# A transformer layer on eight cores: stages of the attention scores, the first MLP's residual, and the key-bias and value products in another order

**Profile.** How to read it: one execution, slowest core, us unless ns; L and a number is a source line. 1 busy time by engine, 2 the same in 40 slices (tenths; PEclk the granted TensorE clock), 3 DMA queues, 4 the chain that set the end, 5 groups by cost and what they waited for, 6 DMA issues and landing times.

```text
span 92.5 us, 1578 instructions; the slowest of 8 cores (89.8 to 92.5 us)
## 1 busy us (share of the span) xinstructions
PE 83.3 (90%) x573; PEld 66.4 (72%) x573; DVE 61.6 (67%) x161; ACT 54.0 (58%) x114; POOL 30.1 (33%) x49
## 2 busy tenths in 40 slices
PE   5947999999999998999998989999999997699960
PEld 1313579777878785999885669999898573499950
DVE  5368236999844486999997548858616747657670
ACT  6304278679992837986999757772423470276500
POOL 5841000946489631573553540001260004000000
PEclk9997599999999999999999999999999999999999
DMA  1478977999995000007988060000000000000003
GB/s 40 90 111 189 303 194 239 313 340 273 338 367 196 4 0 0 0 11 197 236 218 197 0 170 0 0 0 0 0 0 0 7 0 0 4 0 0 0 0 113
DMA packets 6007, 9.60 MB, mean 104 GB/s; under 512 B 752, under 2 KB 4080, under 8 KB 6000
## 3 DMA queue, kind: packets, MB, share of 16 engines
q1 hardware_dynamic: 5136, 7.15, 26.6%
q0 software_dynamic: 864, 2.36, 10.4%
HBM read 6.88 MB, written 0.26 MB: 77 GB/s over the span
## 4 chain that ended last, share of the span: by engine, by line
PE 59%; DVE 25%; DMA 4%; POOL 4%; issue 3%; ACT 1%; SPq 0%; DVEq 0%
PE bank L776 29%; DMA x_in<-in_x 4%; PE bank L858 3%; PE bank L869 3%; PE bank L1086 3%; POOL rstd L234 3%; PE bank L963 2%; DVE hn L632 2%; PE bank L850 2%; PE bank L845 2%; DVE up_raw L606 2%; PE bank L843 2%; PE bank L787 2%; DVE gate_raw L606 2%; DVE bnst L626 2%
## 5 line engine op out<-in xcount | busy, mean ns | idle before, releaser
L234 POOL TENSOR_TENSOR rstd<-mv,neg_half 128x1 f32<-128x1 f32 x8 | 4.6, 575 | 24.7 <-DVE mv L628 24.7
L702 DVE SCALAR_TENSOR_TENSOR probs<-bank,columns,probs 128x256 f32<-128x256 f32 x12 | 5.8, 482 | 5.3 <-ACT probs L456 5.0
L456 ACT ACTIVATE probs<-bank,columns 128x256 f32<-128x256 f32 x12 | 5.7, 474 | 5.2 <-PE bank L776 4.9
L782 PE MATMUL bank<-zeros_b 128*128 128x512 bf16 x21 | 7.5, 482 | 1.1 <-DVE zeros_b L492 1.1
L243 POOL TENSOR_TENSOR wfc_lo<-wfc_raw,wfc_hi 128x512 fp32r<-128x512 f32 x4 | 5.1, 1276 | 9.6 <-ACT wfc_hi L339 9.6
L564 DVE TENSOR_REDUCE m<-bank 128x2 f32<-128x512 f32 (+1 forms) x12 | 7.5, 680 | 0.2
L776 PE MATMUL bank<-wproj_raw,probs 128*128 128x256 f32 x32 | 7.4, 379 | 0.0
L349 ACT ACTIVATE probs<-bank 128x512 f32<-128x512 f32 x12 | 6.7, 597 | 0.4 <-PE bank L858 0.2
L776 PEld LDWEIGHTS bank<-wproj_raw,probs 128*128 128x128 f32 x32 | 5.9, 190 | 0.7
L776 PE MATMUL bank<-in_hi,gate_8bit 128*128 128x256 f32 x24 | 5.0, 288 | 0.9 <-DVE in_hi L669 0.9
L858 PE MATMUL bank<-mid_lo,kst 128*128 128x256 f32 x24 | 5.5, 321 | 0.1
(11 more groups left out here) (225 smaller groups left out, 237.5 us busy)
## 6 DMA issues: line engine op xcount, KB each, us to landing
wfc_raw<-in_wfc SPq DMA_DIRECT2D x1, 1024.0 KB, 8.2
wproj_raw<-in_wproj SPq DMA_DIRECT2D x1, 1024.0 KB, 18.1
gate_raw<-in_gate_w SPq DMA_DIRECT2D x1, 768.0 KB, 14.5
up_raw<-in_up_w SPq DMA_DIRECT2D x1, 768.0 KB, 16.1
down_raw<-in_down_w SPq DMA_DIRECT2D x1, 768.0 KB, 19.5
gate_raw<-gate_lift POOLq DMA_DIRECT2D x2, 384.0 KB, 3.5
up_raw<-up_lift POOLq DMA_DIRECT2D x2, 384.0 KB, 4.2
down_raw<-down_lift POOLq DMA_DIRECT2D x2, 384.0 KB, 3.5
```

The lines of the kernel that those rows point to most:

```text
L234: pool.tensor_tensor(dst, src, neg_half[:, 0:dst.shape[1]], ALU.pow).then_inc(E(ok), 1)
L456: act.activation(silu[:, t, :], banks[pairs[t % 3][0]][:, 0:S], ACT.Silu, scale=col["gate_scale"][:, t:t + 1]).then_inc(E("silu"), 1)
L702: dve.scalar_tensor_tensor(out=full[:, t, :], in0=banks[pairs[t % 3][1]][:, 0:S], scalar=col["up_scale"][:, t:t + 1], in1=silu[:, t, :], o ...
L782: pe.matmul(banks[b][:, :], zeros_b[:, :], zeros_b[:, :].unsqueeze(1).broadcast_to([P, 4, P]), start=True, stop=True)
```

**Timings so far.**

| what | before |
|---|---|
| measured time, median of 2 runs | 93.81 us (93.8 to 93.82) |
| profiled execution, its own time | 94.32 us |
| span of the slowest core (core 3) in it | 92.5 us; the eight cores 89.8 to 92.5 us |
| mean granted clock of TensorE, core 3 / core 0 | 0.982 / 1.000 |
| TensorE busy | 83.3 us (90%) |
| VectorE busy | 61.6 us (67%) |
| ScalarE busy | 54.0 us (58%) |
| GpSimd busy | 30.1 us (33%) |

**Reference program.**

```python
x = x + attn_a(layernorm(x))      # ln, q/k/v (16 heads, one key and value head), causal softmax, wo, + res;
                                  # ln, gelu(h @ wfc + bfc) @ wproj + bproj + res
x = x + ffn(layernorm(x))         # silu(gate) * up, down; weights rounded to 8 bits, scales
x = x + attn_b(layernorm(x))      # one head of width 256: softmax(q k / 16) v, output product, biases
x = x + ffn(layernorm(x))
```

**Change tried.** Scores of the first attention begin after three of the four selection products, and the fourth goes to bank 7 and is copied by ScalarE. VectorE makes its part of the first norm before the selection matrices, copies the last two turned maxima (before, one of them), and does so ahead of the weight rounding; half of the gate weights' rounding moves from the first MLP into the attention. Two of ScalarE's four roundings of the MLP's weights stand behind all exponentials. VectorE adds the first MLP's residual as it copies the banks out, in place of two TensorE products and two ScalarE copies. The key-bias product stands ahead of the first feed-forward instead of in the second attention, and the value products of that attention stand behind its scores.

```diff
-            pool.wait_ge(E("y"), 1)
+            pool.wait_ge(E("y"), HALVES)
...
-            wfc_low(2)
             pool.tensor_tensor(xb[:, :, :], x_in[:, :, :], row["bproj"].unsqueeze(1).broadcast_to([P, HALVES, H]),
                                ALU.add).then_inc(E("xb"), 1)
+            wfc_low(2)
...
             round_fc(0)
+            stack(3, 7)
+            maxima(0, 0, 2, 0)
             round_fc(1)
-            maxima(0, 0, 2, 0)
-            round_fc(2)
...
             maxima(4, 2, 2, 1)
-            exps(4, 5, 6)
-            maxima(5, 4, 2, 1)
-            exps(7)
-            exps(8, 9, 10, 11)
+            exps(4, 5, 6, 7, 8, 9, 10, 11)
+            round_fc(2)
+            round_fc(3)
             act.wait_ge(E("pv"), 3)
             act.activation(att_raw[1][:, 2 * P:], banks[7][:, 2 * P:], ACT.Copy).then_inc(E("raw1b"), 1)
-            round_fc(3)
...
-            def keep(i):
-
-                act.wait_ge(E(f"hn_{i}"), 3)
-                act.activation(cur2[:, i, :], banks[PROJ[i]][:, 0:H], ACT.Copy).then_inc(E("cur2"), 1)
...
             split(3, 1, 7)
-            keep(1)
             act.wait_ge(E("mqk"), 1)
             act.activation(mqk, blocks(banks[6][:, :], KT), ACT.Copy, scale=H ** -0.5).then_inc(E("mqk_kept"), 1)
+            act.wait_ge(E("key_bias_made"), 1)
+            act.activation(key_bias[:, :], banks[1][:, 0:H], ACT.Copy, scale=H ** -0.5).then_inc(E("key_bias"), 1)
...
             act.activation(shift[:, :], banks[0][:, 0:KT + 1], ACT.Copy, scale=H ** -0.5).then_inc(E("shift"), 1)
-            act.activation(key_bias[:, :], banks[0][:, H:2 * H], ACT.Copy, scale=H ** -0.5).then_inc(E("key_bias"), 1)
-            act.wait_ge(E("vw"), 1)
-            act.activation(vw[:, 0, :], banks[7][:, 0:H], ACT.Copy).then_inc(E("vw_act"), 1)
             act.wait_ge(E("shift"), 1)
...
                 act.wait_ge(E("nmb"), i + 1)
                 act.activation(pb[:, i, :], banks[(3, 0)[i]][:, 0:S], ACT.Exp, bias=nmb[:, i:i + 1],
                                accum_out=sumb[:, i:i + 1]).then_inc(E("pb"), 1)
-            act.wait_ge(E("pt"), 2)
...
-            for i in range(HALVES):
-                selections(i, *(((0, 2), (0, 1)), ((1,), (2,)))[i])
             dve.wait_ge(E("loaded_columns"), 16)
             dve.wait_ge(E("T_1"), 1)
             dve.tensor_scalar(in_full[:, 0, tokens(1)], banks[2][:, tile(0)], col["ln1_g"][:, 0:1], col["ln1_b"][:, 0:1],
                               ALU.mult, ALU.add).then_inc(E("in1_dve"), 1)
...
+            for i in range(HALVES):
+                selections(i, *(((0, 2), (0, 1)), ((1,), (2,)))[i])
+
+            def normalised_twice(i):
...
-            def stack(r, b):
-                dve.wait_ge(E("selq"), r + 1)
-                dve.tensor_copy(qst[0:STACK, 2 * r:2 * r + 2, :], blocks(banks[b][0:STACK, :], 2)).then_inc(E("qst_odd"), 1)
-
...
-            stack(1, 1)
-            stack(3, 5)
+            dve.wait_ge(E("selq"), 2)
+            dve.tensor_copy(qst[0:STACK, 2:4, :], blocks(banks[1][0:STACK, :], 2)).then_inc(E("qst_odd"), 1)
...
-            maxima(0)
-            maxima(1)
+            for s in range(4):
+                maxima(s)
             dve.wait_ge(E("vp"), 1)
             dve.tensor_copy(vaug[:, :, 0:HD], blocks(banks[7][:, 0:2 * HD], HALVES)).then_inc(E("v"), 1)
-            for s in range(2, 12):
+            for s in range(4, 12):
                 maxima(s)
+            turned_maxima(5, 4, 5)
+            turned_maxima(6, 6, 4)
+            dve.wait_ge(E("pv"), 1)
+            dve.tensor_copy(att_raw[0][:, :], banks[7][:, :]).then_inc(E("raw0"), 1)
...
             lifted("gate", 0)
-            turned_maxima(6, 6)
-            dve.wait_ge(E("pv"), 1)
-            dve.tensor_copy(att_raw[0][:, :], banks[7][:, :]).then_inc(E("raw0"), 1)
...
             normalise(1, 0, 4, 0, HEADS)
+            lifted("gate", 1)
             dve.wait_ge(E("pv"), 2)
...
-            for name, c in (("gate", 1), ("up", 0), ("up", 1), ("down", 0)):
+            lift_on("gate", 1)
+            for name, c in (("up", 0), ("up", 1), ("down", 0)):
                 lifted(name, c)
...
-            proj_out = [banks[b][:, 0:H] for b in PROJ]
-            dve.wait_ge(E("proj"), 1)
-            stats(3, 0, proj_out[0])
+            def first_mlp_sum(i):
+                dve.wait_ge(E("proj"), i + 1)
+                dve.wait_ge(E("base2"), 1)
+                dve.tensor_tensor(cur2[:, i, :], banks[PROJ[i]][:, 0:H], base2[:, i, :], ALU.add).then_inc(E("cur2"), 1)
+                dve.wait_ge(E("cur2"), i + 1)
+                stats(3, i, cur2[:, i, :])
+
+            first_mlp_sum(0)
             lifted("down", 1)
-            norm(3, 0, proj_out[0])
+            norm(3, 0, cur2[:, 0, :])
             lift_on("down", 1)
-            dve.wait_ge(E("proj"), 2)
-            stats(3, 1, proj_out[1])
-            norm(3, 1, proj_out[1])
+            first_mlp_sum(1)
             split_low(3, 0)
+            norm(3, 1, cur2[:, 1, :])
             split_second(3, 7, 5)
...
+            def key_bias_sum(i):
+
+                dve.wait_ge(E("key_bias"), 1)
+                dve.wait_ge(E(f"hn_{i}"), 4)
+                dve.scalar_tensor_tensor(out=products[:, i, :], in0=hn[:, i, :], scalar=1.0, in1=key_bias[:, :],
+                                         op0=ALU.mult, op1=ALU.mult, accum_out=of_token[:, i:i + 1])\
...
+            key_bias_sum(0)
             norm(4, 1, cur3[:, 1, :])
...
+            key_bias_sum(1)
+            dve.wait_ge(E("shift"), 1)
...
-            dve.wait_ge(E("vw"), 2)
-            dve.tensor_copy(vw[:, 1, :], banks[1][:, 0:H]).then_inc(E("vw_dve"), 1)
-            dve.wait_ge(E("pt"), 1)
-            dve.tensor_copy(pb_t[:, :, tokens(0)], blocks(banks[4][:, 0:H], KT)).then_inc(E("pb_dve"), 1)
+            dve.wait_ge(E("vw"), 1)
+            dve.tensor_copy(vw[:, 0, :], banks[7][:, 0:H]).then_inc(E("vw_dve"), 1)
+            for i in range(HALVES):
+                dve.wait_ge(E("pt"), i + 1)
+                dve.tensor_copy(pb_t[:, :, tokens(i)], blocks(banks[(4, 2)[i]][:, 0:H], KT)).then_inc(E("pb_t"), 1)
...
-            for r, b in enumerate((0, 1, 2, 5)):
-                select(r, b)
+            for r in range(3):
+                select(r, r)
             pe.wait_ge(E("masks"), 1)
             pe.wait_ge(E("kst"), 1)
-            pe.wait_ge(E("v_t"), 1)
             scores(0)
+            select(3, 7)
             scores(1)
             scores(2)
+            pe.wait_ge(E("max"), 1)
+            turn_maxima(0, 0, 2)
+            scores(3)
+            pe.wait_ge(E("v_t"), 1)
...
+            pe.wait_ge(E("max"), 12)
+            turn_maxima(1, 6, 2, b=4)
...
+            pe.wait_ge(E("m_dve"), 1)
             pe.wait_ge(E("exp"), 6)
...
-            pe.wait_ge(E("max"), 12)
-            turn_maxima(1, 6, 2)
...
+
...
+            pe.wait_ge(E("attn"), 1)
+            turn(5, attn[:, 0, :]).then_inc(E("ts0"), 1)
             pe.wait_ge(E("raw"), 1)
...
-            pe.wait_ge(E("attn"), 1)
-            turn(5, attn[:, 0, :]).then_inc(E("ts0"), 1)
...
             pe.wait_ge(E("wqk"), 2)
             for c in range(3):
                 project(0, c)
-            pe.wait_ge(E("base2"), 1)
-            residual(PROJ[0], base2, 0, False)
             project(0, 3).then_inc(E("proj"), 1)
             for c in range(3):
                 project(1, c)
-            residual(PROJ[1], base2, 1, False)
             pe.wait_ge(E("hn_0"), 3)
             turn(0, hn[:, 0, :]).then_inc(E("T_0"), 1)
...
+            def key_bias_product(k):
+                return pe.matmul(banks[1][:, 0:H], b[:, KT + k:KT + k + 1].broadcast_to([P, P]), wqk[:, k, :],
+                                 start=(k == 0), stop=(k == 1))
+
+            pe.wait_ge(E("cur2"), 1)
+            key_bias_product(0)
             pe.wait_ge(E("hn_1"), 3)
             turn_apart(7, 5, hn[:, 1, :]).then_inc(E("T_1"), 1)
-            warm(4, 1)
+            key_bias_product(1).then_inc(E("key_bias_made"), 1)
...
-            def values_out(i):
-                accumulate([(banks[(7, 1)[i]][:, 0:H], in_full[:, k, tokens(i)], wvo[:, k, :]) for k in range(KT)])\
-                    .then_inc(E("vw"), 1)
-
             query_bias(0)
             pe.wait_ge(E("hn_0"), 4)
             turn(4, hn[:, 0, :]).then_inc(E("T_0"), 1)
             query_bias(1)
-            pe.wait_ge(E("wvo_kept"), 1)
-            pe.wait_ge(E("in4_0"), 1)
-            values_out(0)
             accumulate([(banks[0][:, KT:KT + 1], b[:, k:k + 1].broadcast_to([P, P]), b[:, KT + k:KT + k + 1])
-                        for k in range(KT)])
+                        for k in range(KT)]).then_inc(E("z"), 1)
+            warm(1, 2)
             pe.wait_ge(E("hn_1"), 4)
             turn_apart(2, 3, hn[:, 1, :]).then_inc(E("T_1"), 1)
...
+            def values_out(i, k):
+                return pe.matmul(banks[(7, 1)[i]][:, 0:H], in_full[:, k, tokens(i)], wvo[:, k, :], start=(k == 0), stop=(k == 1))
+
```

(96 more changed lines are left out.)

**Estimate beforehand.** The prediction took short chains between TensorE and VectorE to bound the kernel where the change acts; gains of 0.7 + 0.45 + 0.85 = 2.0 us turn 93.81 into about 91.8 us, 8 times in 10 between 90.6 and 93.0.

**After the run.** Run time went up by 3.8%.

| | before | changed |
|---|---|---|
| measured time, median (lowest to highest) | 94.31 us (93.4 to 101.97, 10 runs) | 97.81 us (96.84 to 100.52, 11 runs) |
| span of the slowest core in the profile | 92.5 us | 96.0 us |
| span of the fastest core in the profile | 89.8 us | 92.7 us |
| TensorE / VectorE / GpSimd busy, slowest core | 83.3 / 61.6 / 30.1 us | 84.3 / 66.7 / 31.9 us |

The ratio is 1.0381, with a 95% interval of 1.0329 to 1.0432. Medians and spreads in this document count every execution, while ratios and intervals leave out the slow ones, in which one die ran over 1% longer at a lower granted clock or the time lay over 1.5% above the kernel's fastest.

The account below looks back on a forecast made before the run.

Parts of the forecast that it names:

- gains of 0.7, 0.45 and 0.85 us: Gains booked for the first attention, the first MLP and the second attention, in this order; their sum is 2.0 us.
- The moved gate rounding: First attention: about 0.9 us of rounding ahead of the second half's copy takes some gain back; 0.7 us booked.
- the forecast's way to the other side: TensorE's clock drops in a new gap on the slowest core, rounding delays the second half: 94.2 us, no own chance.
- The first MLP: VectorE has about 0.9 us less before the first half's norm, the new eviction costs 0.4 us; 0.45 us gain booked.
- The first scores start 0.5 us earlier: First attention: with three selections ahead and VectorE's second stack copy gone, the first reduction starts about 0.5 us earlier.
- an earlier turn of the last maxima: First attention, near the end: two shifted scores wait for a turned maximum; turning it earlier removes about 0.5 us.
- The second attention gains 0.85 us: Product after the last norm starts 1.0 us earlier; value products overrun the exponentials' wait by about 0.15 us; 0.85 us booked.

Follow-up runs that it names:

- the kernel with both places mended: Changed kernel with the second gate half's rounding back in the first MLP and GpSimd's bias addition held until the norm is done: 95.21 us, ratio 1.0152.

**Why the prediction was wrong.**

**The cause.** The change made the kernel 3.8% slower (97.81 against 94.31 us) because it put VectorE operations on the critical path at moments when GpSimd was working. There one norm took 1.72 instead of 0.41 us, and the two operations that round the second half of the gate weights took 2.31 instead of 0.91 us. Each collision cost 1.3 us: with GpSimd's work held back beside the rounding, the fastest core took 91.4 us instead of 92.7, and with its addition held back beside the norm, the way from that norm to the end of the feed-forward took 9.95 us instead of 11.24. With the rounding moved back and the addition held, the kernel took 95.21 us where the one before took 94.42 (ratio 1.0152, 0.9954 to 1.035), and a core at full clock took 90.1 us, against 92.7 changed and 89.8 before.

**The forecast was 91.8 us, faster.** It booked gains of 0.7, 0.45 and 0.85 us. On cores at full clock the changed kernel loses 2.1 us by the first norm behind the first attention and 0.9 us from there to the end of the first feed-forward, gains 0.6 us from there to the second attention's first reduction, and loses 0.4 us in the last feed-forward. This adds up to 2.8 of the 2.9 us. The steps of the forecast:

- *The moved gate rounding costs about 0.9 us and takes back some of a gain in the first attention, which leaves 0.7 us.* This failed most. 0.9 us is what the two operations take without company (0.55 and 0.36 us, measured with GpSimd's subtractions held back). Beside them they took 1.01 and 1.30 us, and those of the first half, moved behind another copy, 1.38 and 1.33 us. The second half's copy came at 29.00 us instead of 26.29. The warning stood in the trace of before, core 0, where one of these operations took 1.65 us beside a GpSimd addition, and 0.55 us elsewhere:

```profile
35.27 2.09 POOL L279 TENSOR_TENSOR xb<-xb,base 128x512 f32<-128x512 f32 x1 [2.96 <-ACT base L380]
36.12 1.65 DVE L584 TENSOR_SCALAR gate_lift<-gate_raw 128x768 int16<-128x768 int16 x1
```

- *TensorE's clock may drop in a new gap, and the time is then 94.2 us.* This was the forecast's way to the other side, and 3.6 us too low. The clock did drop behind the new gap on two of eight cores (0.50 from 31 to 34 us), and a core lost 1.5 us by it. Three kernels have the 2.1 us gap: the changed one, and the changed one with only the GpSimd addition held or only the first MLP's residual put back. In their traces the clock fell at 29 to 32 us on 8 of 24 cores, in the traces of the five kernels without it on none of 40 (on one of these it fell at 34 us). So the fall goes with the gap, and it adds to the loss of the slowest core. How much it adds isn't settled, as the clock fell elsewhere too, in the kernel before as well (0.50 at 9 to 10 us on two cores). The page "TensorE: Matmul & The Clock Gate" of the Trainium skill, section "What's actually happening", says that the low clock is the default state and activity releases it. The rows of core 0 agree: the clock was back at 1.00 from 35 us, after TensorE had been busy without a gap from 30 us.
- *The first MLP: the new eviction costs 0.4 us, less work stands ahead of it, 0.45 us gained.* The eviction took 0.42 us, as said. But the norm behind it, which now reads SBUF instead of a bank, took 1.72 us, where the forecast booked nothing. With the GpSimd addition held it took 0.41 us; with the addition in place and a bank as source 0.54 us. From the first norm to the end of the feed-forward the changed kernel took 29.3 us instead of 28.4. Without the norm's extra 1.31 us this would be 0.4 us less than before (an estimate from these rows), so the rest of this step was about right.
- *The first scores start 0.5 us earlier, and an earlier turn of the last maxima removes 0.5 us.* The first reduction did come at 12.82 instead of 13.47 us. But the way from there to the value products took 8.9 instead of 8.1 us, which gave it back. From the value products to the first half's transposes it took 2.8 instead of 3.1 us, so the earlier turn was worth 0.3 us. A likely reason for the first, argued and not tried: TensorE is busy without a gap from 10 to 20 us in both kernels, so the selection products that no longer stood ahead of the scores stood among them, and with them the turn of the last maxima. Stretch from 15 to 20 us (columns as above), before on core 0 and changed on core 5:

```profile
15.00:20.00 5.00, 5.00 (x37) 1.00 0.97 332
```

```profile
15.00:20.00 5.00, 5.00 (x36) 1.00 0.95 313
```

- *The second attention gains 0.85 us.* The mechanism held, the size was a little off: from the feed-forward's end to the first reduction it is 8.87 us, against 9.47 us before, 0.6 us gained. The turn and copy took 1.07 us instead of 0.85; the value products overran nothing.

So two things were wrong: two collisions of 1.3 us each were not booked at all, and the gains of the first attention were over-booked. Without the collisions there is still no gain. In the kernel with both places mended, the full-clock core is 0.1 us ahead after the first attention, loses 0.6 us in the first MLP (where the rounding is back, and both halves pay the eviction), gains 0.6 us in the second attention and loses 0.4 us in the last feed-forward, 0.3 us in all. The first half's rounding still takes 2.7 us instead of 1.3 us there, beside GpSimd; TensorE has no idle time of note ahead of the transposes behind it (27.18 us, 27.03 before), so the rows show no cost of this one by itself.

The page "SBUF — State Buffer" of the Trainium skill, section "Who interferes with whom", says that VectorE and GpSimd share a pair of ports, that one-source operations such as `tensor_scalar` can take both pairs, that whoever issues first has the shared pair for the whole instruction while the other fully blocks, and that an instruction with at most one SBUF input, outside the modes that take both pairs, doesn't contend. The durations agree with such a block: 1.72 us with SBUF as source, 0.54 us with a bank, 0.41 us with GpSimd held. The order of issue isn't settled by them, as the norm's recorded start (51.76 us) lies ahead of the addition's (52.30 us) although the norm was the one that waited.

**What to carry to other kernels.**

Before moving a VectorE operation from SBUF to SBUF, or changing a source from a bank to SBUF, look at what GpSimd does in that stretch: the same operation took 0.36 us or 1.30 us, and holding GpSimd's off-path work by one wait brought the kernel from 3.8% to 1.2% above the one before. Spread in an operation's own durations (0.55 and 1.65 us here) is the sign to look for before the change. And before an earlier start of one engine's row of work is booked as a gain, look whether the engine that feeds it has any gap: here TensorE had none from 10 to 20 us, and a start 0.65 us earlier was given back.

**What the runs showed that was not expected.**

GpSimd's issue of a DMA, 0.88 us beside the norm, did not slow the norm (0.41 us); its addition did.

An addition of VectorE with both sources in SBUF was slow beside GpSimd too. In the changed kernel one addition to the gate weights took 2.05 us beside GpSimd's addition of 2.09 us; before, and with the rounding moved back, a rounding lay there and took 1.65 us, and the same addition 0.96 us.

The last feed-forward lost 0.4 us. From the context's eviction to the last scaling it is 13.2 us in the changed kernel and 12.9 us before. In the kernel before, VectorE's last product starts 0.10 us after ScalarE's activation has ended; in the changed kernel it starts 0.47 us after it, though nothing in the profile holds it. Before, core 0:

```profile
83.90 0.48 ACT L456 ACTIVATE probs<-bank,columns 128x256 f32<-128x256 f32 x1 [0.63 <-PE bank L776]
...
84.48 0.48 DVE L702 SCALAR_TENSOR_TENSOR probs<-bank,columns,probs 128x256 f32<-128x256 f32 x1 [0.59 <-ACT probs L456]
```

Changed, core 5:

```profile
86.35 0.48 ACT L449 ACTIVATE probs<-bank,columns 128x256 f32<-128x256 f32 x1 [0.63 <-PE bank L778]
...
87.30 0.48 DVE L697 SCALAR_TENSOR_TENSOR probs<-bank,columns,probs 128x256 f32<-128x256 f32 x1 [0.96 <-ACT probs L449]
```

The delay stays in every variant of the changed kernel but the one with the first MLP's residual put back on TensorE, and it is absent in the kernel before with only the rounding moved into the attention. VectorE has 164 instructions in the changed kernel and 161 before. What causes it was not tried.
